# A stack of four graph layers on one core: where the selection matrices are built, and on which engine

## The chip, the cores and the metric

The kernel runs on one core of a Trainium2 chip. A core has a matrix engine (TensorE, PE in the profile), a vector engine (VectorE, DVE), a scalar engine (ScalarE, ACT), GpSimd (POOL), and a queue engine (SyncE, SP) that here only issues transfers. Each engine works through its own instructions in order; they meet through semaphores. The metric is the device time of one execution, in microseconds (us).

## The reference

128 nodes with 512 features, 4096 edges (`src`, `dst`). Four layers in a row, each on `h = relu(layernorm(x))`, each added to `x`:

```
L0: attention over the adjacency mask, 8 heads, then an MLP 512 -> 2048 -> 512
L1: x0, x1 = lin(h)                         # 4 planes of 128
    tpw = radial MLP of the edge features   # 4096 x 4 x 128 path weights
    s = x[sender]; p1 = w1*s0*y0; p2 = w2*s0*y1..3; p3 = w3*s1*y0; p4 = w4*(s1 . y)
    segment_sum over the receiver, then an output lin
L2: rst = (1+eps) h + segment_sum(h[src]);  MLP 512 -> 1024 -> 512, + h
L3: relu(h W1 + b1) W2 + b2, plus its segment_sum over the edges
```

The edge stage of L1 (gather of the sender's rows, messages, scatter to the receiver) is done with matrices of zeros and ones: a sender matrix `gsel` (node x edge) that gathers, and a receiver matrix `oh` (edge x node) that scatters, 128 x 128 for each of 32 chunks of 128 edges.

## The kernel before, in words

Everything is written out by hand: each engine has one list of instructions, and their order in the code is their order on the chip. Four stages matter here.

Attention (about 28 to 50 us). VectorE scales the softmax rows (`prob`, L674), then copies the transposed rows (`probT`, L677), adds `oT` (L680) and, when the projection is done (`proj_mm`), forms `xr` (L686), its statistics and, after GpSimd's power (`root(3)`, L321), the normalised `zn` (L577). Between these, TensorE makes the path weights `tpw` chunk by chunk into four banks (`paths`, L857 and L858) and ScalarE copies them out (`tpw_out`, L402). After `zn` TensorE transposes it, and ScalarE (`xn_out`, L408) and VectorE (L698) write the transposed `hT` that starts the MLP.

MLP (about 55 to 81 us): TensorE L970 and L952 to L954, 16 blocks.

Third norm (about 81 to 94 us): residual and statistics on VectorE, `root(4)` on GpSimd, then `nscale` (L725), the path weights of chunk 26 (L590, L591), the rounded halves `xup_hi` and `xup_lo` (L728, L729) that the gather multiplies, and `times_y0` (L596), a product with y0 over `tpw` for the chunks that have not had it yet. Chunks 21 to 25 get it from GpSimd (L362).

Edge loop (about 93 to 156 us): for a chunk, TensorE gathers (L1000, L1001), ScalarE copies one product and scales the receiver matrix three times (`tdot` L466, `ysel` L474), VectorE does five operations (`messages`, L739 to L749), ScalarE rounds (`ac_hi`, L480), GpSimd subtracts (`ac_lo`, L369), and TensorE scatters (L1009 to L1019). The scatter of a chunk is issued three chunks after its gather.

GpSimd's list sets much of the order. After its part of the narrow (bf16) receiver matrices `ohd` it waits for the third variance (`root(3)`), adds `xr` to the residual `xs` (L341), then builds the 32 wide (fp32r) receiver matrices `oh` by comparison (L345), 16 sender matrices by comparison with a broadcast row of sender numbers `src_i` (L352), and only then comes to `root(4)`, the five `times_y0`, and the loop. The other 16 sender matrices are built inside the loop, two for every three chunks. The rows `src_i` come by two transfers of 1 MB: the first behind the weights `w1` and `w2`, the second after the MLP's first product.

On-chip memory is laid out by hand too, with tiles that lie over others that are no longer used. `oh` lies over `wv` and `wout`, so it can be written only when these have been multiplied (`v_mm`, `proj_mm`).

Of the kernel before, what the change touches and what calls it, by code (L numbers as in the profile page):

```python
# [6 lines left out]
D = 512  # L7
DB = D // 128
E = 4096
EC = E // 128  # L10
# [6 lines left out]
F0B = F0 // 128  # L17
# [15 lines left out]
Y0_POOL = 5  # L33
# [11 lines left out]
def gnn_stack(nc, x_d, cols_d, idx_d, srow_d, feat_d, wm23_d, w4_d, brow_d, b31_d,  # L45
# [5 lines left out]
    with ctx:  # L51
# [20 lines left out]
        l2w1 = at("l2w1", o_wqk, [128, DB, F2], f32)  # L72
# [45 lines left out]
        hid0 = [at(f"hid0_{i}", o_wqk + i * 512, [128, 128], f32) for i in range(4)]  # L118
        hid0_hi = [at(f"hid0_hi{i}", o_wqk + (4 + i) * 512, [128, 128], f32r) for i in range(4)]
        hid0_lo = [at(f"hid0_lo{i}", o_wqk + (8 + i) * 512, [128, 128], f32r) for i in range(4)]  # L120
        assert 4 * 128 * (F0B + EC // 2) <= 4 * DB * 2 * D


        o_src = (o_wqk + 4 * 128 * F0B, o_w1)
# [7 lines left out]
        ohd = at("ohd", o_w2 + EC * 256, [128, EC, 128], bf16)  # L132

        o = o_w1 + 4 * 128 * (EC // 2)
# [4 lines left out]
        assert o <= o_w2  # L139
# [33 lines left out]
        hn = sb("hn", [128, D], f32)  # L173
        zn = sb("zn", [128, D], f32)
# [54 lines left out]
        y0_in, y0_pool = sem("y0_in"), sem("y0_pool")  # L229
# [18 lines left out]
        y0_by_pool = tuple(c for c in range(T_MLP, EC) if c not in by_dve)[:Y0_POOL]  # L248
        y0_early, y0_late = (tuple(c for c in cs if c not in by_dve + y0_by_pool)
# [19 lines left out]
        def _(sp):  # L269
# [12 lines left out]
            sp.dma_start(b31[:, :], b31_d.partition_broadcast(128)).then_inc(in_small, 16)  # L282
            sp.wait_ge(rad_mm, 12)
# [23 lines left out]
        def _(pool):  # L307
# [28 lines left out]
            pool.tensor_tensor(xs[:, :], xs[:, :], brow[:, 1, :], ALU.add).then_inc(hb_ready, 1)  # L336
            root(3)

# [3 lines left out]

            pool.wait_ge(proj_mm, 1)
            for c in range(EC):
                pool.tensor_scalar(oh[:, c, :], iota_row[:, :], end_f[:, 1, c:c + 1], None,  # L345
                                   ALU.is_equal).then_inc(oh_ready, 1)


            def select(c):

                g, i = divmod(c, EC // 2)
                pool.tensor_scalar(gsel[g][:, i, :], src_i[g][:, i * 128:(i + 1) * 128], iota_p[:, :], None,  # L352
                                   ALU.is_equal).then_inc(gsel_ready, 1)

            pool.wait_ge(in_srow[0], 16)
            for c in range(EC // 2):
                select(c)
            root(4)

            for c in y0_by_pool:  # L360
                pool.wait_ge(*taken(c))
                pool.tensor_scalar(tpw[:, c, 128:384], tpw[:, c, 128:384], cols[:, C_Y + 4 * c:C_Y + 4 * c + 1], None,  # L362
                                   ALU.mult).then_inc(y0_pool, 1)
            pool.wait_ge(in_srow[1], 16)
            for c in range(EC):

                b = c % UNROLL
# [4 lines left out]
                if c % 3 < 2 and EC // 2 + c // 3 * 2 + c % 3 < EC:  # L372
                    select(EC // 2 + c // 3 * 2 + c % 3)
# [793 lines left out]
```

## Time and profile before

| what | us |
|---|---|
| median of 3 runs (190.67 to 191.17) | 190.86 |
| span of the profiled execution | 187.9 |
| what lies around the span (median minus span; the page gives no other time of the profiled execution) | 3.0 |
| TensorE busy | 171.4 (91%) |
| VectorE busy | 143.0 (76%) |
| ScalarE busy | 119.7 (64%) |
| GpSimd busy | 110.9 (59%) |

The page gives the busy time of each engine, which is an average over stages with different limits. What an edit is worth is read from the timeline of its own stage: a row gives the start, the duration, the engine, the line, the tiles, and in brackets how long the engine stood idle before the instruction and what released it.

### The profile page before, as it was taken

How to read it: one execution, taken by the hardware profiler on the slowest of the kernel's cores; microseconds unless marked ns; L12 is line 12 of the kernel's file. 1: busy time of each engine (PE TensorE's matmuls, PEld its weight loads, DVE VectorE, ACT ScalarE, POOL GpSimd, SP SyncE). 2: the span in 40 equal slices, each digit the busy share in tenths (PEclk: the TensorE clock that was granted, in tenths of full speed). 3: DMA queues.
4: the chain of work that ended last, by engine and by line, in shares of the span. 5: the costliest groups of instructions: out<-in, count | busy, mean ns of one | idle time of the engine just before them, and what ended most of it. 6: DMA issues, size and time to landing. Idle time of an engine off the chain costs nothing. (4 is left out here: it accounts for less than half of the span.)

```text
span 187.9 us, 3375 instructions
## 1 busy us (share of the span) xinstructions
PE 171.4 (91%) x937; PEld 129.5 (69%) x939; DVE 143.0 (76%) x392; ACT 119.7 (64%) x308; POOL 110.9 (59%) x132
## 2 busy tenths in 40 slices
PE   7999996999989999994679699999999998699994
PEld 2344795767669999983547477777777766389962
DVE  0699998922397988770789899999999975796351
ACT  2345880756379777665298599999999951077300
POOL 2179200000099999999959599999997770730010
PEclk9958999699999999999699999999999999999998
DMA  6999204999940000060000000099200000000001
GB/s 112 423 411 405 54 3 129 424 424 429 417 192 2 0 3 0 0 228 0 0 0 2 0 0 0 14 356 425 101 0 0 3 0 0 0 3 2 0 0 56
DMA packets 4011, 21.70 MB, mean 115 GB/s; under 512 B 717, under 2 KB 1485, under 8 KB 2062
## 3 DMA queue, kind: packets, MB, share of 16 engines
q1 hardware_dynamic: 3822, 21.26, 29.1%
q10 hardware_dynamic: 176, 0.27, 0.6%
q8 instruction: 7, 0.11, 0.2%
q14 instruction: 6, 0.05, 0.1%
HBM read 21.27 MB, written 0.26 MB: 115 GB/s over the span
## 5 line engine op out<-in xcount | busy, mean ns | idle before, releaser
L369 POOL TENSOR_TENSOR ac_lo<-prod,ac_hi 128x512 fp32r<-128x512 f32 x32 | 41.0, 1282 | 10.4 <-ACT ac_hi L480 10.4
L321 POOL TENSOR_TENSOR rstd<-ve,neghalf 128x1 f32<-128x1 f32 x6 | 3.8, 634 | 57.6 <-DVE ve L544 57.6
L474 ACT ACTIVATE ysel<-oh,cols 128x128 f32 (+1 forms) x96 | 31.3, 393 | 0.0
L1009 PE MATMUL bank<-ysel,prod 128*128 128x384 f32 x64 | 26.0, 487 | 1.9 <-DVE prod L749 1.9
L402 ACT ACTIVATE tpw<-bank 128x512 f32<-128x512 f32 x29 | 15.5, 612 | 18.6 <-PE bank L858 18.6
L345 POOL TENSOR_SCALAR oh<-iota_row,end_f 128x128 fp32r<-128x128 f32 x32 | 26.7, 852 | 0.0
L480 ACT ACTIVATE ac_hi<-prod 128x512 fp32r<-128x512 f32 x32 | 20.1, 628 | 5.5 <-DVE prod L746 3.9
L352 POOL TENSOR_SCALAR gsel<-src_i,iota_p 128x128 fp32r<-128x128 int32 x32 | 19.9, 630 | 0.0
L857 PE MATMUL bank<-w4hi,stk 128*128 128x512 f32 x32 | 15.6, 486 | 4.3 <-DVE tpw L591 4.3
L1011 PEld LDWEIGHTS bank<-oh,prod 128*128 128x128 f32 x64 | 12.1, 189 | 8.5
L746 DVE TENSOR_TENSOR prod<-bank,tpw 128x384 f32<-128x384 f32 x32 | 17.4, 543 | 0.0
L749 DVE TENSOR_TENSOR prod<-tdot,tpw 128x128 f32<-128x128 f32 x32 | 17.3, 539 | 0.0
L970 PE MATMUL bank<-hT,w 128*128 128x128 f32 x128 | 16.6, 275 | 0.2 <-issue 0.2
L970 PEld LDWEIGHTS bank<-hT,w 128*128 128x128 f32 x128 | 15.5, 191 | 0.6 <-ACT hT L408 0.6
L1009 PEld LDWEIGHTS bank<-ysel,prod 128*128 128x128 f32 x64 | 11.8, 188 | 5.2 <-issue 1.6
L1016 PE MATMUL bank<-ac_hi,oh 128*128 128x512 f32 x32 | 15.2, 476 | 0.0
L1019 PE MATMUL bank<-ac_lo,oh 128*128 128x512 f32 x32 | 13.3, 415 | 1.1 <-POOL ac_lo L369 1.0
L858 PE MATMUL bank<-w4lo,stk 128*128 128x512 f32 x32 | 13.9, 435 | 0.0
L395 ACT ACTIVATE hid<-bank 128x512 f32<-128x512 f32 x12 | 7.2, 597 | 9.7 <-PE bank L841 5.6
L1000 PE MATMUL bank<-xup_hi,gsel 128*128 128x512 f32 x32 | 13.1, 411 | 0.0
L741 DVE TENSOR_TENSOR prod<-bank,tpw 128x256 f32<-128x256 f32 x32 | 13.1, 409 | 0.0
L1001 PE MATMUL bank<-xup_lo,gsel 128*128 128x512 f32 x32 | 13.0, 405 | 0.0
(172 smaller groups left out, 421.6 us busy)
## 6 DMA issues: line engine op xcount, KB each, us to landing
w<-in_w SPq DMA_DIRECT2D x8, 1024.0 KB, 11.9
l2w<-in_l2w SPq DMA_DIRECT2D x2, 2048.0 KB, 9.8
wqk<-in_wqk SPq DMA_DIRECT2D x1, 2048.0 KB, 9.0
src_i<-in_srow SPq DMA_DIRECT2D x2, 1024.0 KB, 13.3
wv<-in_wv SPq DMA_DIRECT2D x1, 1024.0 KB, 11.1
wout<-in_wout SPq DMA_DIRECT2D x1, 1024.0 KB, 14.5
brow<-in_brow SPq DMA_DIRECT2D x1, 768.0 KB, 12.5
xs<-in_x SPq DMA_DIRECT2D x1, 256.0 KB, 4.7
```

The source lines that it names most:

```text
L345: pool.tensor_scalar(oh[:, c, :], iota_row[:, :], end_f[:, 1, c:c + 1], None, ALU.is_equal).then_inc(oh_ready, 1)
L352: pool.tensor_scalar(gsel[g][:, i, :], src_i[g][:, i * 128:(i + 1) * 128], iota_p[:, :], None, ALU.is_equal).then_inc(gsel_ready, 1)
L369: pool.tensor_tensor(ac_lo[b][:, :], prod[b][:, 1:5, :].rearrange("p q u -> p (q u)"), ac_hi[b][:, :], ALU.subtract).then_inc(ac_left, 1)
L402: act.activation(tpw[:, c, :], P[4 + c % 4][:, :], ACT.Copy, scale=PATH_SCALE).then_inc(tpw_act, 1)
L474: last = act.activation(ysel[k][:, m, :], one, ACT.Copy, scale=y_of(c, m + 1))
L480: act.activation(ac_hi[k][:, :], prod[k][:, 1:5, :].rearrange("p q u -> p (q u)"), ACT.Copy).then_inc(ac_rounded, 1)
L746: dve.tensor_tensor(p[:, 2:5, :], g[:, 128:512].rearrange("p (m u) -> p m u", m=3), w[:, 2:3, :].broadcast_to([128, 3, 128]), ALU.mult).th ...
L749: dve.tensor_tensor(p[:, 5, :], t[:, :], w[:, 3, :], ALU.mult).then_inc(prod_ready, 1)
L857: pe.matmul(P[4 + c % 4][:, :], h, w4hi[:, :], start=True, stop=False)
L970: last = pe.matmul(P[f % 3][:, 0:128], w1[:, f // 4, j, f % 4 * 128:(f % 4 + 1) * 128], hT[:, j, :], start=j == 0, stop=j == DB - 1, skip_ ...
L1009: pe.matmul(P[7][:, 0:384], p[:, 0, :], ysel[k][:, :, :].rearrange("p m n -> p (m n)"), start=first, stop=last, skip_group_check=True)
L1016: pe.matmul(P[6][:, :], oh[:, c, :], ac_hi[k][:, :], start=first, stop=False, skip_group_check=True)
```

## The change

Five things are altered together.

1. The sender matrices: VectorE builds all 32 in two comparisons of 2048 columns, in place over `src_i`, after the softmax rows and ahead of the copy of `probT`. GpSimd builds none.
2. The receiver matrices: GpSimd copies the narrow `ohd` to the wide `oh` in eight pieces of four chunks. Four wait for `v_mm`, two for `proj_mm`; the last two come behind `root(3)` and wait for `zn`. ScalarE waits for all eight before it writes `tpw` chunk 16, since `ohd` now lies over chunks 16 to 19; TensorE waits for the same count ahead of the edge loop.
3. The residual add of `xr` moves behind the last two pieces, just ahead of `root(4)`.
4. `times_y0` of chunks 21 to 25 goes from GpSimd to VectorE.
5. Both `src_i` transfers are issued when the query and key products are done, ahead of `w1` and `w2`. `l2w1` gets its own place in the second half of `w1` and is fetched after the MLP's first product instead of half-way through the edge loop. The MLP's small tiles `hid0` move to other homes.

```
-        l2w1 = at("l2w1", o_wqk, [128, DB, F2], f32)
...
-        o_src = (o_wqk + 4 * 128 * F0B, o_w1)
+        o_src = (o_wqk, o_wqk + 4 * E // 2)
...
-        ohd = at("ohd", o_w2 + EC * 256, [128, EC, 128], bf16)
+        ohd = at("ohd", o_tpw + 16 * chunk_bytes, [128, EC, 128], bf16)
+        l2w1 = at("l2w1", o_w1 + 4 * 128 * (EC), [128, DB, F2], f32)
...
+            sp.wait_ge(qk_mm, 2)
+            for g in range(2):
+                sp.dma_start(src_i[g][:, :], srow_d[g * E // 2:(g + 1) * E // 2].partition_broadcast(128))\
+                  .then_inc(in_srow[g], 16)
             sp.wait_ge(rad_mm, 12)
...
+            def widen(parts):
+                n = EC // OH_PARTS
+                for k in parts:
+                    pool.tensor_copy(oh[:, k * n:(k + 1) * n, :], ohd[:, k * n:(k + 1) * n, :]).then_inc(oh_ready, 1)
...
-            act.wait_ge(oh_ready, EC)
...
+            for g in range(2):
+                dve.wait_ge(in_srow[g], 16)
+                dve.tensor_scalar(gsel[g][:, :, :].rearrange("p c e -> p (c e)"), src_i[g][:, :], iota_p[:, :], None,
+                                  ALU.is_equal).then_inc(gsel_ready, 1)
             dve.wait_ge(probT_mm, 1)
...
-                pe.wait_ge(gsel_ready, c + 1)
+                pe.wait_ge(gsel_ready, c // (EC // 2) + 1)
```

GpSimd's list from the second bias add to the first subtraction of the edge loop, before:

```order
L336 TENSOR_TENSOR xs<-xs,brow 128x512
L321 TENSOR_TENSOR rstd<-ve,neghalf 128x1
L341 TENSOR_TENSOR xs<-xs,xr 128x512
L345 TENSOR_SCALAR oh<-iota_row,end_f 128x128 x32
L352 TENSOR_SCALAR gsel_111<-src_i_109,iota_p 128x128 x16
L321 TENSOR_TENSOR rstd<-ve,neghalf 128x1
L362 TENSOR_SCALAR tpw<-tpw,cols 128x256 x5
L369 TENSOR_TENSOR ac_lo_136<-prod_128,ac_hi_132 128x512
```

The same piece of GpSimd's list now, with the waits:

```order
L335 TENSOR_TENSOR xs<-xs,brow 128x512
L341 CAST oh<-ohd 128x512 [waits v_mm,onehots_pool,onehots]
L341 CAST oh<-ohd 128x512 x3
L341 CAST oh<-ohd 128x512 [waits proj_mm]
L341 CAST oh<-ohd 128x512
L320 TENSOR_TENSOR rstd<-ve,neghalf 128x1 [waits var_ready]
L341 CAST oh<-ohd 128x512 [waits h_ready]
L341 CAST oh<-ohd 128x512
L355 TENSOR_TENSOR xs<-xs,xr 128x512 [waits hb_ready,xr_ready]
L320 TENSOR_TENSOR rstd<-ve,neghalf 128x1 [waits var_ready]
L362 TENSOR_TENSOR ac_lo_124<-prod_116,ac_hi_120 128x512 [waits ac_rounded]
```

Between the two powers there stood 49 instructions and now stand three; ahead of the first one stand six copies that were not there.

ScalarE's list around the copies of the path weights and the second norm's `hT`, now:

```order
L426 ACTIVATE probT<-bank 128x512 [waits probT_mm]
L392 ACTIVATE tpw<-bank 128x512 [waits tpw_mm] x8
L392 ACTIVATE tpw<-bank 128x512 [waits tpw_mm,oh_ready]
L398 ACTIVATE hT<-bank,cols 128x128 [waits hT_ready]
L398 ACTIVATE hT<-bank,cols 128x128
```

Before, nine path weight copies stood there with no wait for `oh_ready`; the ninth now carries it, and `hT` is behind it.

VectorE's list from the scaled softmax rows on, now (`gsel_98` and `gsel_99` are the two halves):

```order
L665 TENSOR_SCALAR prob<-prob,srec 128x128 x3
L669 TENSOR_SCALAR gsel_98<-src_i_96,iota_p 128x2048 [waits in_srow_0]
L669 TENSOR_SCALAR gsel_99<-src_i_97,iota_p 128x2048 [waits in_srow_1]
L672 COPY probT<-bank 128x512 [waits probT_mm]
L675 TENSOR_TENSOR oT<-bank,cols 128x512 [waits o_mm]
```

The two rows in the middle are new. Ahead of the edge loop VectorE has eight `times_y0` where it had three.

## Rows read from the trace of the kernel before

**Rows 1.** The page: granted TensorE clock and transfer rate in 40 slices.

```profile
PEclk9958999699999999999699999999999999999998
...
GB/s 112 423 411 405 54 3 129 424 424 429 417 192 2 0 3 0 0 228 0 0 0 2 0 0 0 14 356 425 101 0 0 3 0 0 0 3 2 0 0 56
```

**Rows 2.** Timeline of VectorE, 82 to 105 us: start us, duration us, instruction.

```profile
82.62 0.15 DVE L544 TENSOR_SCALAR ve<-mv 128x1 f32<-128x1 f32 x1
...
89.98 0.15 DVE L725 TENSOR_SCALAR nscale<-rstd 128x1 f32<-128x1 f32 x1 [5.56 <-POOL rstd L321]
...
91.68 0.75 DVE L729 SCALAR_TENSOR_TENSOR xup_lo<-bank,nscale,xup_hi 128x512 fp32r<-128x512 f32 x1
92.34 1.40 DVE L596 TENSOR_SCALAR tpw<-tpw,cols 128x256 f32<-128x256 f32 x3
94.48 0.35 DVE L739 SCALAR_TENSOR_TENSOR tdot<-bank,cols,tdot 128x128 f32<-128x128 f32 x1 [0.74 <-ACT tdot L466]
...
101.79 1.70 DVE L596 TENSOR_SCALAR tpw<-tpw,cols 128x256 f32<-128x256 f32 x2
```

**Rows 3.** Timeline of GpSimd, 50 to 95 us.

```profile
51.27 0.57 POOL L321 TENSOR_TENSOR rstd<-ve,neghalf 128x1 f32<-128x1 f32 x1 [31.26 <-DVE ve L544]
51.81 1.29 POOL L341 TENSOR_TENSOR xs<-xs,xr 128x512 f32<-128x512 f32 x1
...
79.76 9.66 POOL L352 TENSOR_SCALAR gsel<-src_i,iota_p 128x128 fp32r<-128x128 int32 x16
89.38 0.56 POOL L321 TENSOR_TENSOR rstd<-ve,neghalf 128x1 f32<-128x1 f32 x1
```

**Rows 4.** Timeline of TensorE: queries and keys, MLP, lift, restart, two gathers.

```profile
20.45 7.31 PE L888 MATMUL bank<-hT,wqk 128*128 128x128 f32 x64
...
55.19 2.92 PE L970 MATMUL bank<-hT,w 128*128 128x128 f32 x24 [0.16 <-issue]
...
84.73 1.05 PE L990 MATMUL bank<-wup,hT 128*128 128x128 f32 x8
...
91.04 0.80 PE L857 MATMUL bank<-w4hi,stk 128*128 128x512 f32 x1 [4.33 <-DVE tpw L591]
...
120.47 0.40 PE L1000 MATMUL bank<-xup_hi,gsel 128*128 128x512 f32 x1
...
122.26 0.40 PE L1000 MATMUL bank<-xup_hi,gsel 128*128 128x512 f32 x1
```

**Rows 5.** Timeline of VectorE, 38 to 54 us.

```profile
38.17 0.87 DVE L674 TENSOR_SCALAR prob<-prob,srec 128x128 f32<-128x128 f32 x4
42.39 0.69 DVE L677 COPY probT<-bank 128x512 f32<-128x512 f32 x1 [3.35 <-PE bank L919]
...
49.37 0.69 DVE L686 TENSOR_TENSOR xr<-bank,un 128x512 f32<-128x512 f32 x1 [3.88 <-PE bank L936]
...
51.88 1.51 DVE L577 TENSOR_SCALAR zn<-xr,mv,rstd 128x512 f32<-128x512 f32 x1 [0.68 <-POOL rstd L321]
```

**Rows 6.** Groups by line and form, VectorE: count, busy us, mean ns of one.

```profile
L692 DVE TENSOR_TENSOR w_lo<-w,w_hi 128x512 fp32r<-128x512 f32 x16 | 11.3, 703 | 2.1 <-ACT w_hi L457 1.9
...
L710 DVE TENSOR_TENSOR hid_lo<-hid,hid_hi 128x128 fp32r<-128x128 f32 x16 | 4.5, 283 | 2.1 <-ACT hid_hi L448 2.1
...
L550 DVE TENSOR_SCALAR hn<-xs,mv 128x512 f32<-128x512 f32 x1 | 0.5, 475 | 0.0
```

**Rows 7.** Groups by line and form, GpSimd.

```profile
L379 POOL TENSOR_SCALAR un<-hn,rstd 128x512 f32<-128x512 f32 x1 | 1.6, 1571 | 0.0
```

**Rows 8.** Timeline of ScalarE, 54 to 56 us.

```profile
54.14 0.80 ACT L408 ACTIVATE hT<-bank,cols 128x128 f32<-128x128 f32 x2 [1.26 <-PE bank L835]
54.84 2.05 ACT L402 ACTIVATE tpw<-bank 128x512 f32<-128x512 f32 x4
```

**Rows 9.** The line L345 by itself: shortest, median, longest of its 32 comparisons, ns.

```profile
L345 POOL TENSOR_SCALAR oh<-iota_row,end_f x32: 595/830/1201, 53.1 to 79.2; 128x128 fp32r<-128x128 f32 x32
```

**Rows 10.** The line L749 by itself.

```profile
L749 DVE TENSOR_TENSOR prod<-tdot,tpw x32: 281/600/802, 95.8 to 153.4; 128x128 f32<-128x128 f32 x32
```

More of the change, by code:

```diff
@@ L32 @@
 POOL_OH = 10
-Y0_POOL = 5
+OH_PARTS = 8
 WARM = 12
@@ L115, in gnn_stack @@
         l2w2_lo = at("l2w2_lo", o_tpw, [128, F2B, D], f32r)
[L118 to L121, printed above, removed]
-        o_src = (o_wqk + 4 * 128 * F0B, o_w1)
+        o_src = (o_wqk, o_wqk + 4 * E // 2)
         src_i = [at(f"src_i{g}", o_src[g], [128, E // 2], i32) for g in range(2)]
@@ L138, in gnn_stack @@
         o += UNROLL * 512
-        assert o <= o_w2
+        assert o <= o_w1 + 4 * 128 * EC
         xup_hi = at("xup_hi", o_w2, [128, D], f32r)
@@ L173, in gnn_stack @@
         hn = sb("hn", [128, D], f32)
+        o_zn = cursor[0]
         zn = sb("zn", [128, D], f32)
@@ L182, in gnn_stack @@
         rstd = sb("rstd", [128, 1], f32)
+        o_vn = cursor[0]
         vn = sb("vn", [128, D], f32)
@@ L186, in gnn_stack @@
         srec = sb("srec", [128, H], f32)
+        o_oT = cursor[0]
         oT = sb("oT", [128, DB, 128], f32)
+        hid0 = [at(f"hid0_{i}", o_vn + i * 512, [128, 128], f32) for i in range(4)]
+        hid0_hi = [at(f"hid0_hi{i}", o_oT + i * 512, [128, 128], f32r) for i in range(4)]
+        hid0_lo = [at(f"hid0_lo{i}", o_zn + i * 512, [128, 128], f32r) for i in range(4)]
         r3 = sb("r3", [128, F3 + 1], f32)
@@ L247, in gnn_stack @@
         y0_on_the_way = tuple(c for c in by_dve if c >= T_MLP)
-        y0_by_pool = tuple(c for c in range(T_MLP, EC) if c not in by_dve)[:Y0_POOL]
-        y0_early, y0_late = (tuple(c for c in cs if c not in by_dve + y0_by_pool)
+        y0_early, y0_late = (tuple(c for c in cs if c not in by_dve)
                              for cs in (range(T_MLP, T_LIFT + 2), range(T_LIFT + 2, EC)))
@@ L336, in _ @@
             pool.tensor_tensor(xs[:, :], xs[:, :], brow[:, 1, :], ALU.add).then_inc(hb_ready, 1)
+            def widen(parts):
+                n = EC // OH_PARTS
+                for k in parts:
+                    pool.tensor_copy(oh[:, k * n:(k + 1) * n, :], ohd[:, k * n:(k + 1) * n, :]).then_inc(oh_ready, 1)
+            pool.wait_ge(onehots, 2 * EC - POOL_OH)
+            pool.wait_ge(onehots_pool, POOL_OH)
+            pool.wait_ge(v_mm, 1)
+            widen(range(OH_PARTS // 2))
+            pool.wait_ge(proj_mm, 1)
+            widen(range(OH_PARTS // 2, OH_PARTS - 2))
             root(3)
+            pool.wait_ge(h_ready, 3)
+            widen(range(OH_PARTS - 2, OH_PARTS))
             pool.wait_ge(xr_ready, 1)
@@ L341, in _ @@
             pool.tensor_tensor(xs[:, :], xs[:, :], xr[:, :], ALU.add).then_inc(hb_ready, 1)
[L343 to L357, printed above, removed]
-            root(4)
[L360 to L364, printed above, removed]
+            root(4)
             for c in range(EC):
@@ L370, in _ @@
                                    ALU.subtract).then_inc(ac_left, 1)
-                if c % 3 < 2 and EC // 2 + c // 3 * 2 + c % 3 < EC:
-                    select(EC // 2 + c // 3 * 2 + c % 3)
             root(5)
@@ L436, in _ @@
             act.activation(probT[:, 4:8, :], P[1][:, :], ACT.Copy).then_inc(probT_act, 1)
-            tpw_out(range(T_SOFT, T_NORM2 - 2))
+            tpw_out(range(T_SOFT, 16))
+            act.wait_ge(oh_ready, OH_PARTS)
+            tpw_out(range(16, T_NORM2 - 2))
             act.wait_ge(hT_ready, 2)
@@ L759, in _ @@
             dve.wait_ge(tpw_dve, len(by_dve))
[L760 to L761 removed]
+            dve.wait_ge(y0_in, EC - len(y0_on_the_way))
             with dve.Fori(1, EC // UNROLL) as i:
@@ L1020, in scatter @@
                           skip_group_check=True).then_inc(scattered, 1)
-            pe.wait_ge(oh_ready, EC)
+            pe.wait_ge(oh_ready, OH_PARTS)
             for c in range(EC + LAG):
```

11 lines of the change are left out of this document (2 added, 9 removed).

## The prediction, made before the result was known

> **What bounds the kernel now.** I read the page first, then the timelines of the stages that the edits touch, engine by engine, then the groups for durations. The page says that TensorE is busy most of the time, but the slices of its clock show two places where the engine ran at the lower level (slices 8 and 20, digits 6) [rows 1]; the second lies at 89 to 94 us. There the timeline of VectorE shows one wait: `nscale` stands idle 5.56 us for GpSimd's power [rows 2]. The variance it is made of was ready at 82.62 + 0.15 = 82.77 us; the power starts at 89.38, the instant GpSimd has finished its comparisons [rows 3]. So GpSimd's queue, not its operation, is what ends last between 84.4 and 90 us: TensorE idles 4.33 us for it, and runs its next matrices slower (0.80 us for the first) [rows 4]. Elsewhere the bound is another. In the MLP and in the settled edge loop TensorE follows its own pace: gathers start at 120.47 and 122.26, 1.79 us a chunk [rows 4]. VectorE is nearly as full there, since `prod` L749 takes 0.28 us free and 0.60 in the median [rows 10]. In attention the chain is TensorE to VectorE to GpSimd and back [rows 5, 3].
>
> **The third norm (the gain).** Now GpSimd is idle when the variance comes. The power takes 0.57 us, so it is there by 83.5, ahead of VectorE's copy of `hT`. What is late next is the lift: it ends at 84.73 + 1.05 = 85.78 [rows 4]. Then `xup_lo` takes 0.75 [rows 2] and `xup_hi`, as wide, the same, with a little overlap: from 85.85 to 87.3. Behind it stand eight `times_y0`, not three. The three took 1.40 us beside GpSimd's own five [rows 2], 0.47 each; with GpSimd idle I take 0.37, since the 256 columns must be less than the 0.475 of 512 columns at the same rate [rows 6]. 8 × 0.37 = 2.96: the first `tdot` starts at 90.25, before 94.48. ScalarE's copy of the first product is no longer the last: path weights 30 and 31 and the first gather are four and two matrices of 0.23 us behind 86.5, so it is there by 88.6. Gain 94.48 − 90.25 = **4.2 us** (with 0.47 each 3.4). The five products that move are already in it.
>
> **The loop.** No comparison stands between GpSimd's subtractions. While TensorE sets the pace that gives nothing, but in the first four chunks VectorE has the lead and L749 waits until GpSimd's subtraction ends; two of these subtractions started about 0.35 us late behind a comparison. I take **0.7 us**. Below, nothing. Above: the loop's start to end is about 61.5 us, TensorE's own pace is 28 × 1.79 plus four scatters of about 1.33 and the first 1.8, 57 us; the waits in its start-up that could go are about 2.4 us, the rest is the drain. So 0 to 2.4. The pair of late `times_y0` (1.70 us) stays, blocked by a subtraction [rows 2].
>
> **VectorE's two comparisons.** They start at 38.17 + 0.87 = 39.05, and `probT` starts at 42.39 after 3.35 us of idle time [rows 5]: that is the cover. The trace has no operation so wide. `hid_lo` and `w_lo` (one element a cycle) give 0.42 us for 384 columns more, 1.09 ns each and 0.14 fixed [rows 6]. At that rate 2048 columns take 2.4 us, two 4.8, which is 1.4 too long. `hn`, one tensor input in SBUF as here, has 512 columns in 0.475 [rows 6], and (0.475 − 0.14) × 4 + 0.14 = 1.5 or, at half the one-a-cycle slope, 1.3. Two take 2.6 to 3.0: covered. GpSimd's first copy starts at 40.0 and may come between them, up to one copy (0.9 below). I take a delay of **0.3 us**, between 0 and 1.4. All of it shifts the chain, as TensorE waits for `probT` with some 0.1 us to spare.
>
> [...]
>
> **The eight copies.** Their cost t is not in the trace. Nearest: one-input L345 over 128 columns, 0.595 shortest, 0.830 median beside a busy VectorE [rows 9]; one-input 512 columns L379, 1.571 [rows 7]; two-input 512 columns L341, 1.29 [rows 3]. A plain copy has no arithmetic, so I put it between 0.3 (below the 128-column comparison) and 1.57, and take 0.9. Four run from 40.0 to about 45, in GpSimd's idle time. Two start at 49.4, when the projection is done (VectorE's `xr` starts at 49.37 [rows 5]), and end at 49.4 + 1.8 = 51.2; the variance comes at 51.2, so the power still starts at 51.27 and is not delayed. `zn` took 1.51 us because GpSimd's residual add (51.81 to 53.10) ran beside it [rows 5, 3]; that add has moved, so `zn` ends at 51.88 + 0.48 = 52.36 instead of 53.39.
>
> The last two copies begin then, and VectorE's `w2_hi` and `w2_lo` run beside them; L345 took a quarter microsecond more than its shortest in such company [rows 9], so I add 0.5 (0 to 1.1) for both: 52.41 + 1.8 + 0.5 = 54.7. Only then ScalarE writes chunk 16 (a quarter of 2.05, 0.51) and, behind it, `hT` (0.80) [rows 8], ready at 56.0. Before, `hT` was ready at 54.94 and the MLP started 0.25 later, at 55.19 [rows 4]. Now 56.27: **1.1 us later**. In general 0.9 us less t costs 1.8 less here, more t costs 2 for each up to 0.94 and 4 for each beyond, as the power is then late too. The earlier `zn` is worth nothing beyond this: ScalarE's wait is last.
>
> By the Trainium skill (GPSIMD Engine Reference, Performance versus the Vector engine) a one-input loop over 512 elements took 0.769 us, and two inputs share one read port at about 2.6 cycles an element; the 1.29 us of L341 agrees with the second. With 0.77 the MLP would start 0.8 us late and the sum be 187.0.
>
> **At nothing.** The transfers: queries and keys are done at 27.8 [rows 4]; the 2.1 MB of `src_i` need 5 us at the 424 GB/s of the full slices and 9 at the 228 of the slice in which one of them ran alone, which it may not have filled [rows 1]. With about 2 us to the first byte they land between 35 and 39, ahead of 39.05. `w1` and `w2` come up to 6 us later; 8 MB at 425 GB/s then end near 56 instead of 52, with `w2`'s first quarter by 49, and the MLP takes its last parts near 70. `l2w1` is fetched earlier into idle queues. The residual add and the new homes touch no chain. If the transfers were late, each microsecond past 39.5 would shift `probT` by one.
>
> **Sum.** −4.2 − 0.7 + 0.3 + 1.1 = −3.5. Span 187.9 − 3.5 = 184.4; with 3.0 around it **187.4 us**, against the median of 190.86.
>
> **The rivals.**
> - *The comparisons run at one element a cycle.* 2 × 2.4 us instead of the cover: delay 1.4, not 0.3. For it: int32 input, no such row. Against: nothing in the form of the instruction differs from `hn`. 188.5.
> - *More is freed.* A copy takes 0.5 us, ScalarE's wait ends before it matters and the MLP starts 0.3 late; the loop's start-up loses 1.7 us of its waits. For it: TensorE's pace is 57 us against 61.5. 185.6.
> - *The new wait eats the gain.* t near 1.4: power 0.9 late, MLP start 3.1 late, delay 0.5 at `probT`, loop 0.7: −4.9 + 3.6 = −1.3 and, with TensorE idle 3 us before the MLP, its matrices start at the lower clock as at 91 us (0.80 for 0.40 [rows 4]), about 1.2. Net near 0: 190.8.
> - *Slower: ScalarE's wait for the copies at the second norm.* t = 1.57 like L379: power 1.3 late, then 3.1 for two copies plus 1.1 in VectorE's company: `hT` at 59.2, the MLP 4.3 late. With 1.2 at `probT` and 1.4 for the clock, which fell after 4.33 us of idle time in [rows 4], the cost is 6.9 against 4.9: 192.9. It decides from t near 1.4 on. For it: the only one-input row of 512 columns. Against: that row did arithmetic, beside VectorE.
>
> By the Trainium skill (SBUF — State Buffer, Who interferes with whom) the pair of ports that VectorE and GpSimd share is held for a whole instruction and the other blocks fully. Here the row of `zn` agrees, 1.51 us beside a two-input GpSimd operation; the comparisons L345, stretched by VectorE while its own operations kept 0.703 and 0.283 in the mean, show that one-input operations cost VectorE little. By the rule alone the second comparison would wait one whole copy, which stays inside the cover for t up to 0.9.
>
> **How the numbers follow.** Forecast 0.60 (own range 186.5 to 188.3), one element a cycle 0.10, more freed 0.12, gain eaten 0.08, slower 0.10. What a measurement of this kernel can tell from no change is about 0.3%, 0.57 us. The first three cases are faster, 0.82, and a third of "eaten" is too: faster 0.84; same 0.06; slower 0.10. The range of 8 in 10 takes in "more freed" with its lower bound and most of "eaten": 184.9 to 190.4.
>
> **What would show it.** Right: GpSimd's power starts within 0.2 us of the variance at the third norm; first `tdot` about 4.2 less 1.4 us earlier, near 91.7; `hT` of the second norm ends behind chunk 16, released by the copies; MLP starts near 56.5; TensorE's chunk stays 1.79. Wrong: a comparison of more than 1.7 us, `probT` released by VectorE's own queue past 42.8, a copy above 1.2 us, a clock digit of 6 near 56 us, or a loop shorter than 60 us from first `tdot` to last scatter.

## The result, and the profile after

The changed kernel took **183.38 us** in the median (181.65 to 184.41, 4 runs), the kernel before 190.88 (190.67 to 191.17) beside it: ratio 0.9586, 95% interval 0.9536 to 0.9637. Ratios here and below are taken over executions within 1.5% of the fastest of their kernel, medians over all of them. It is faster, as forecast, but by 7.5 us and not by 3.5, and the time lies below the whole range.

The profiled execution took 181.65 us, its span 179.9. The page's clock and transfer rows answer to [rows 1]:

```profile
PEclk9957999999999999999999999999999999999999
...
GB/s 124 430 411 405 98 4 257 404 432 435 410 392 7 0 4 0 0 91 374 7 0 2 2 226 244 0 0 0 0 0 0 4 0 2 0 4 0 0 0 58
```

The digit 6 at 89 to 94 us is gone, and so is that of slice 8. The second has nothing to do with the change: slice 8 is low again in every other trace of the changed kernel and its variants. (The 5 of slice 3, which the prediction passes over, stands in both rows, ahead of every edit.) VectorE's timeline, which answers to [rows 5] and [rows 2] (start us, duration us, instruction; in brackets the idle time before it and what ended it):

```profile
38.08 3.19 DVE L669 TENSOR_SCALAR gsel<-src_i,iota_p 128x2048 fp32r<-128x2048 int32 x2
41.19 0.67 DVE L672 COPY probT<-bank 128x512 f32<-128x512 f32 x1
...
48.09 0.69 DVE L681 TENSOR_TENSOR xr<-bank,un 128x512 f32<-128x512 f32 x1 [3.86 <-PE bank L930]
...
50.60 0.55 DVE L568 TENSOR_SCALAR zn<-xr,mv,rstd 128x512 f32<-128x512 f32 x1 [0.69 <-POOL rstd L320]
...
81.89 0.15 DVE L535 TENSOR_SCALAR ve<-mv 128x1 f32<-128x1 f32 x1
...
85.86 0.75 DVE L724 SCALAR_TENSOR_TENSOR xup_lo<-bank,nscale,xup_hi 128x512 fp32r<-128x512 f32 x1
86.53 2.18 DVE L587 TENSOR_SCALAR tpw<-tpw,cols 128x256 f32<-128x256 f32 x8
88.63 0.34 DVE L734 SCALAR_TENSOR_TENSOR tdot<-bank,cols,tdot 128x128 f32<-128x128 f32 x1
...
95.61 0.60 DVE L587 TENSOR_SCALAR tpw<-tpw,cols 128x256 f32<-128x256 f32 x2
```

From the variance of the third norm (the `ve` at 81.89) to the first `tdot` it is 6.74 us, where [rows 2] give 94.48 − 82.62 = 11.86. The pair of late products takes 0.60, where it took 1.70. GpSimd, answering to [rows 3]:

```profile
38.01 4.28 POOL L341 CAST oh<-ohd 128x512 fp32r<-128x512 bf16 x4 [18.59 <-PE bank L905]
48.12 1.18 POOL L341 CAST oh<-ohd 128x512 fp32r<-128x512 bf16 x2 [5.82 <-PE bank L930]
49.99 0.57 POOL L320 TENSOR_TENSOR rstd<-ve,neghalf 128x1 f32<-128x1 f32 x1 [0.70 <-DVE ve L535]
51.21 1.75 POOL L341 CAST oh<-ohd 128x512 fp32r<-128x512 bf16 x2 [0.65 <-DVE zn L568]
52.94 1.27 POOL L355 TENSOR_TENSOR xs<-xs,xr 128x512 f32<-128x512 f32 x1
82.12 0.72 POOL L320 TENSOR_TENSOR rstd<-ve,neghalf 128x1 f32<-128x1 f32 x1 [27.91 <-DVE ve L535]
```

The power comes 0.23 us after the variance begins and has nothing ahead of it. Two copies in a row, beside VectorE's `xr`, take 1.18, so 0.59 each. ScalarE at the second norm, answering to [rows 8], and TensorE, answering to [rows 4]:

```profile
53.00 0.60 ACT L392 ACTIVATE tpw<-bank 128x512 f32<-128x512 f32 x1 [1.90 <-POOL oh L341]
53.50 0.80 ACT L398 ACTIVATE hT<-bank,cols 128x128 f32<-128x128 f32 x2
```

```profile
54.35 2.94 PE L964 MATMUL bank<-hT,w 128*128 128x128 f32 x24
...
83.99 1.05 PE L984 MATMUL bank<-wup,hT 128*128 128x128 f32 x8
...
118.49 0.40 PE L994 MATMUL bank<-xup_hi,gsel 128*128 128x512 f32 x1
...
120.28 0.40 PE L994 MATMUL bank<-xup_hi,gsel 128*128 128x512 f32 x1
```

The forecast wait is there: ScalarE stands 1.90 us for the last copies, and `hT` comes behind chunk 16. A chunk of the settled loop still costs 1.79 us.

**Five stages.** A span mixes the change with what varies between two executions of one kernel. I therefore cut each trace at the starts of six instructions that all kernels have: the first score matrices on TensorE, `xr`, the third `ve`, the first `tdot`, the fourth `ve`, and the last on VectorE. Here and in the expectations the "third `ve`" is the variance of the third norm, the one that `root(4)` takes, and the "fourth" is the one behind the edge loop; the variance ahead of `root(3)` is an earlier one. In us:

| kernel | scores to xr | xr to ve 3 | ve 3 to tdot | tdot to ve 4 | ve 4 to end |
|---|---|---|---|---|---|
| before | 18.12 | 33.25 | 11.86 | 66.35 | 24.05 |
| before, again | 18.09 | 33.25 | 11.86 | 66.37 | 24.05 |
| changed | 17.44 | 33.80 | 6.74 | 64.14 | 24.03 |
| changed, again | 18.12 | 33.79 | 6.75 | 64.82 | 25.14 |
| changed, third | 18.13 | 33.78 | 6.75 | 64.16 | 24.03 |

The stages repeat to 0.02 us, except that now and then one is 0.7 to 2 us longer (here and in the traces below; in the traces below only the stage that an edit aims at changes otherwise). Where it is, the page shows TensorE's clock below 9 in it; 17.44 is the one first stage without. The change is therefore worth +0.54, −5.11, −2.21 and −0.02: **−6.8 us**. The other 1.2 us of the 8.0 between the two first spans are the first column (0.68) and the start (the first statistics on `xs` began at 4.83 instead of 5.41). The start varies between executions of one kernel: 5.41 and 4.79 in two of the kernel before, 4.59 to 4.83 in the three of the changed one. So does the first column in the changed kernel (17.44 to 18.13).

### The profile page after: what moved, and what is told of

Its sections match the earlier page's. It is cut to its first block, busy times and chain, and to the rows that moved or that the text cites. A ratio compares the mean times of both kernels' runs of the same rounds, so it can differ in the third digit from the quotient of the medians.

```text
span 179.9 us, 3321 instructions
## 1 busy us (share of the span) xinstructions
PE 167.7 (93%) x937; PEld 127.0 (71%) x939; DVE 142.8 (79%) x399; ACT 119.3 (66%) x308; POOL 68.3 (38%) x71
## 4 chain that ended last, share of the span: by engine, by line
PE 70%; DVE 20%; ACT 4%; POOL 2%; issue 2%; DVEq 0%; POOLq 0%
PE bank L1003 10%; PE bank L964 8%; PE bank L839 5%; PE bank L1013 4%; PE bank L1010 3%; PE bank L946 3%; PE bank L1005 3%; PE bank L947 3%; PE bank L994 3%; PE bank L948 3%; PE bank L995 3%; PE bank L867 3%; PE bank L1063 2%; PE bank L835 2%; PE bank L930 2%
## 5 line engine op out<-in xcount | busy, mean ns | idle before, releaser
L341 POOL CAST oh<-ohd 128x512 fp32r<-128x512 bf16 x8 | 7.2, 935 | 25.1 <-PE bank L905 18.6
L744 DVE TENSOR_TENSOR prod<-tdot,tpw 128x128 f32<-128x128 f32 x32 | 16.4, 511 | 0.0
L851 PE MATMUL bank<-w4hi,stk 128*128 128x512 f32 x32 | 14.1, 439 | 1.0 <-ACT tpw L392 1.0
L687 DVE TENSOR_TENSOR w_lo<-w,w_hi 128x512 fp32r<-128x512 f32 x16 | 11.3, 709 | 3.7 <-ACT w_hi L449 3.6
L1013 PE MATMUL bank<-ac_lo,oh 128*128 128x512 f32 x32 | 12.8, 401 | 0.8 <-POOL ac_lo L362 0.8
L852 PE MATMUL bank<-w4lo,stk 128*128 128x512 f32 x32 | 12.6, 392 | 0.0
```

What stands on the lines that cost most here:

```text
L744: dve.tensor_tensor(p[:, 5, :], t[:, :], w[:, 3, :], ALU.mult).then_inc(prod_ready, 1)
L1013: pe.matmul(P[6][:, :], oh[:, c, :], ac_lo[k][:, :], start=False, stop=last, skip_group_check=True).then_inc(scattered, 1)
```

## The experiments

My theory behind the result: the stall at the third norm and GpSimd's comparisons inside the loop each cost more than I had put down, since VectorE's instructions beside an idle GpSimd are shorter than the rows of before could show. The rival: the surplus over 3.5 us is the luck of one execution.

**The two kernels again** (no edit).

> The kernel before once more: how far two executions of one kernel stand apart up to the scores (31.25 us before, 30.65 after in the first traces) and in the clock of slice 8. Theory A (execution): some of its traces have the clock high there, and the span then comes near 186.5. Theory B (change): 187.9 again with the clock low, the same start of the scores within 0.1 us. The rest of the trace is to repeat within 0.2 us by stage: variance to first tdot 11.7, loop 61.6.

> The changed kernel once more, beside the others of this call. The first trace was 8.0 us shorter than that of before, of which 1.3 us lay ahead of the first edit on the path: the input arrived 0.6 us earlier, and TensorE's clock did not fall between 32 and 36 us. Theory A, that this part is a matter of the execution and not of the change: a second trace shows slice 8 at the lower clock, and a span of 181 to 182 us. Theory B, that the early transfers or the copies bring it: the clock stays high there again, span near 180.

Measured: before 190.47 in the median, ratio 1.0039 (0.9991 to 1.0086); changed 183.19, ratio 0.9654 (0.9574 to 0.9733). The start of the scores, 31.25 in the first trace of before, is 30.64 here, as in the changed kernel (30.42 to 30.65). The clock rows of the second and third execution of the changed kernel:

```profile
PEclk9999999699999999999969999999999999889999
```

```profile
PEclk9958999699999999999999999999999999999998
```

The low digits move from one execution to the next, and with them the stage that is longer (digits 88 at 155 to 164 us: last stage 25.14 for 24.03). Slice 8 is low again in both, as the first theory has it. So luck accounts for 1.2 us of the spans, not for the −6.8.

**The stall given back.** Ten copies of 512 columns between tiles that nobody needs, ahead of the fourth power:

```
+            pool.wait_ge(var_ready, 4)
+            for n in range(10):
...
+                t = (zn[:, :], vn[:, :], oT[:, :, :].rearrange("p a b -> p (a b)"))[n % 3]
+                pool.tensor_copy(t, brow[:, 2, :]).then_inc(extra, 1)
             root(4)
```

> The changed kernel with ten copies of 512 fp32 columns on GpSimd between the third variance and its power, about 6 us of extra work at 0.6 each. My theory (the stall of the third norm is worth about 5 us, the larger part of the gain): 5 to 6 us slower than the changed kernel, the clock at the lower level at the restart, first tdot 5 to 6 us later. Rival (most of the gain is in the loop, and VectorE would have waited for the gather anyway): under 3 us slower.

Measured: 188.09, 4.9 above the changed kernel's 183.19; ratio to the kernel before 0.9918 (0.9867 to 0.9968). VectorE there:

```profile
89.05 0.15 DVE L727 TENSOR_SCALAR nscale<-rstd 128x1 f32<-128x1 f32 x1 [4.78 <-POOL rstd L321]
...
90.74 0.75 DVE L731 SCALAR_TENSOR_TENSOR xup_lo<-bank,nscale,xup_hi 128x512 fp32r<-128x512 f32 x1
91.41 2.19 DVE L594 TENSOR_SCALAR tpw<-tpw,cols 128x256 f32<-128x256 f32 x8
93.51 0.35 DVE L741 SCALAR_TENSOR_TENSOR tdot<-bank,cols,tdot 128x128 f32<-128x128 f32 x1
```

Third `ve` to `tdot` is 11.05, 4.30 more than in the changed kernel, where 5 to 6 was expected: the power comes 5.78 later, but most of the difference is hidden, since in the changed kernel VectorE takes up `rstd` only 0.76 after it is ready and then waits 0.47 for the lift. TensorE's clock between `xup_lo` and the first `tdot` is at 0.52. Every other stage is as in the changed kernel: 33.78, 64.15, 24.03. The wait in GpSimd's queue makes most of this stage's gain, and nothing else moves with it.

**The comparisons back in the loop, into a scratch tile.** Sixteen of 128 columns between the subtractions, as before the change:

```
                                    ALU.subtract).then_inc(ac_left, 1)
+                n = c // 3 * 2 + c % 3
+                if c % 3 < 2 and n < EC // 2:
...
+                    pool.tensor_scalar(zn[:, n % 4 * 128:n % 4 * 128 + 128], iota_row[:, :], iota_p[:, :], None,
+                                       ALU.is_equal).then_inc(extra, 1)
```

> The changed kernel with sixteen 128-column comparisons put back between GpSimd's subtractions, two for three chunks, into a tile that nothing reads. My theory: what the loop gained over my 0.7 us (2.2 us in the traces) came mostly from the pair of late times_y0, 2.2 us before and 1.1 now, which a comparison ahead of the subtraction had pushed under it; with the comparisons back the loop from first tdot to the copy of msg is 61 us or more, 1.5 to 2.2 longer. Rival (the loop runs at TensorE's pace of 1.79 us whatever GpSimd does): 0 to 0.5 us longer.

Measured: 184.69, ratio 0.974 (0.9677 to 0.9804). The loop stage went from 64.14 to 66.30, all but 0.05 of the way back to before. VectorE at the late pair, the second product of the pair by itself, and GpSimd:

```profile
98.08 1.70 DVE L594 TENSOR_SCALAR tpw<-tpw,cols 128x256 f32<-128x256 f32 x2
100.31 0.35 DVE L741 SCALAR_TENSOR_TENSOR tdot<-bank,cols,tdot 128x128 f32<-128x128 f32 x1 [0.53 <-DVE tpw L594]
```

```profile
98.34 1.43 DVE L594 TENSOR_SCALAR tpw<-tpw,cols 128x256 f32<-128x256 f32 x1
```

```profile
96.73 1.28 POOL L363 TENSOR_TENSOR ac_lo<-prod,ac_hi 128x512 fp32r<-128x512 f32 x1
98.35 1.27 POOL L363 TENSOR_TENSOR ac_lo<-prod,ac_hi 128x512 fp32r<-128x512 f32 x1 [0.34 <-ACT ac_hi L479]
```

In the changed kernel the same two instructions, second product and subtraction, are:

```profile
95.88 0.34 DVE L587 TENSOR_SCALAR tpw<-tpw,cols 128x256 f32<-128x256 f32 x1
```

```profile
95.91 1.44 POOL L362 TENSOR_TENSOR ac_lo<-prod,ac_hi 128x512 fp32r<-128x512 f32 x1 [0.37 <-ACT ac_hi L472]
```

The two meet in both kernels, and almost at the same moment. With comparisons in the loop (four traces: this one, two of the kernel before, and the next run) the subtraction starts within 0.01 us of the second product, and the product is held up, 1.43 to 1.44 us. Without them (the other ten) it starts 0.03 to 0.06 behind, the product is through in 0.34, and the subtraction is the one held up (1.41 to 1.45 for 1.28). What releases this subtraction is ScalarE's rounding in both, not a comparison; the comparisons act on it only through what comes earlier. So half of the loop's gain, 1.08 us, hangs on a shift of a few hundredths of a microsecond. It fell the same way in all 14 traces, but it could not have been read from durations.

The other 1.1 us lie in the chunks around the pair. VectorE's last product of a chunk (L744 in the changed kernel) accounts for 0.8 of it: 32 of them take 17.19 us here and 16.36 in the changed kernel. What the comparisons cost is therefore time that VectorE is held up. That the moment of each subtraction does this, and not GpSimd's busy time as such, is argued from these rows; no run separates the two.

**The products with y0 alone.** The kernel before with `Y0_POOL = 0`: VectorE makes the five of chunks 21 to 25 too, nothing else changes.

> The kernel before with only one part of the change: the five late products with y0 are made by VectorE instead of GpSimd; the selections by GpSimd, beside the loop and ahead of root(4), stay. Before: third ve to first tdot 11.86 (three products in 1.40), first tdot to fourth ve 66.35 to 66.37 (late pair 1.70). Theory A (what slows the loop is GpSimd's selections, which push its ac_lo onto VectorE's instructions between SBUF tiles; the stall is root(4) in GpSimd's queue): third ve to tdot 12.5 to 12.8 (eight products in about 2.2), the loop 66.2 to 66.5 with the late pair at 1.70, the time 0.6 to 0.9 us above before. Rival B (GpSimd's y0 products were what made VectorE's slow): the loop falls to about 64.2 and the pair to 0.6, the time 1.2 to 1.6 below before.

Measured: 189.26, ratio 0.9981 (0.9934 to 1.0027); stages 33.23, 11.82, 66.36.

```profile
92.04 2.18 DVE L596 TENSOR_SCALAR tpw<-tpw,cols 128x256 f32<-128x256 f32 x8
94.14 0.34 DVE L739 SCALAR_TENSOR_TENSOR tdot<-bank,cols,tdot 128x128 f32<-128x128 f32 x1
...
101.44 1.70 DVE L596 TENSOR_SCALAR tpw<-tpw,cols 128x256 f32<-128x256 f32 x2
```

The loop is at 66.36 and the pair at 1.70, so the rival is out. But the stage did not grow to 12.5 to 12.8 either, as my own theory had it. Five more products cost nothing there, because in the kernel before the three were done 0.74 ahead of the first `tdot`, which waited for ScalarE's copy of TensorE's first product [rows 2]. From `xup_lo` to the first `tdot` the mean clock was 0.52 in the kernel before and is 1.00 in the changed kernel (rows of stretches: from:to and length us, then busy us of each engine and, behind POOL, the clock):

```profile
91.70:94.50 2.80, 2.80 (x8) 2.21 (x7) 2.06 (x5) 1.69 (x4) 2.80 (x4) 0.52 0.00 0
```

```profile
85.90:88.60 2.70, 2.70 (x13) 1.90 (x11) 2.70 (x9) 2.70 (x9) 0.00 (x0) 1.00 0.02 6
```

**The residual add at its old place**, behind the third power and ahead of the last two copies:

```
             root(3)
-            pool.wait_ge(h_ready, 3)
-            widen(range(OH_PARTS - 2, OH_PARTS))
-
             pool.wait_ge(xr_ready, 1)
             pool.wait_ge(hb_ready, 2)
             pool.tensor_tensor(xs[:, :], xs[:, :], xr[:, :], ALU.add).then_inc(hb_ready, 1)
+            pool.wait_ge(h_ready, 3)
+            widen(range(OH_PARTS - 2, OH_PARTS))
+
             root(4)
```

> The changed kernel with the residual add moved back to where it stood (GpSimd, right behind root(3) and ahead of the last two copies). In the changed kernel zn took 0.55 us with GpSimd idle, the copies ended at 53.0 and the MLP began 6.26 us after xr; from xr to the third ve it was 33.79 to 33.80. Theory A (the new place is worth something: a two-input GpSimd instruction holds up VectorE's zn and delays the last copies for which ScalarE waits): zn takes 1.5 us again, the last copy ends 1.3 later, xr to third ve becomes 34.9 to 35.2, the time rises by 1.0 to 1.4 us against the changed kernel. Rival B (ScalarE's wait is no longer the one that ends last, so the place is worth nothing): zn 1.5, but xr to third ve 33.8 to 34.1 and the time within 0.3 us.

Measured: 185.35, ratio 0.9802 (0.9713 to 0.9892). VectorE, GpSimd:

```profile
52.60 1.50 DVE L568 TENSOR_SCALAR zn<-xr,mv,rstd 128x512 f32<-128x512 f32 x1 [0.69 <-POOL rstd L320]
```

```profile
52.53 1.29 POOL L352 TENSOR_TENSOR xs<-xs,xr 128x512 f32<-128x512 f32 x1
54.17 1.75 POOL L341 CAST oh<-ohd 128x512 fp32r<-128x512 bf16 x2 [0.35 <-DVE zn L568]
```

`zn` takes 1.50 for 0.55, and `xr` to third `ve` becomes 34.74 for 33.79 (34.9 to 35.2 was expected): the same 0.95, us for us, since the last copies wait for `zn` and ScalarE for them. The time rose by more than this one stage: the clock was low for longer in this execution (scores to `xr` 19.46, loop 64.79). It is the stage that shows what the place is worth, not the median.

**The second comparison behind `oT`.**

```
-            for g in range(2):
-                dve.wait_ge(in_srow[g], 16)
...
+            dve.wait_ge(in_srow[0], 16)
+            dve.tensor_scalar(gsel[0][:, :, :].rearrange("p c e -> p (c e)"), src_i[0][:, :], iota_p[:, :], None,
+                              ALU.is_equal).then_inc(gsel_ready, 1)
             dve.wait_ge(probT_mm, 1)
...
+            dve.wait_ge(in_srow[1], 16)
+            dve.tensor_scalar(gsel[1][:, :, :].rearrange("p c e -> p (c e)"), src_i[1][:, :], iota_p[:, :], None,
+                              ALU.is_equal).then_inc(gsel_ready, 1)
             tpw_out(range(T_ATTN, T_PROJ))
```

> The changed kernel with the second of the two long comparisons moved on VectorE from ahead of the copy of probT to behind the copies of oT, into the 3.9 us that VectorE stands idle for the projection. Theory A (the second comparison is what made TensorE wait 0.8 us for probT): probT is copied some 0.8 to 1.5 us sooner, scores to xr falls from 18.12 (with a clock dip in it) or 17.44 (without) to about 17.3 or 16.7, the time falls by 0.6 to 0.9 us. Rival B (the landing of src_i and not the comparisons sets probT, or the clock takes the gain back): scores to xr within 0.2 of 18.1 or 17.4, time the same.

Measured: 183.86, ratio 0.97 (0.9637 to 0.9764), scores to `xr` 18.09. VectorE:

```profile
38.69 1.28 DVE L668 TENSOR_SCALAR gsel<-src_i,iota_p 128x2048 fp32r<-128x2048 int32 x1
42.04 0.69 DVE L671 COPY probT<-bank 128x512 f32<-128x512 f32 x1 [2.08 <-PE bank L915]
...
45.06 1.27 DVE L678 TENSOR_SCALAR gsel<-src_i,iota_p 128x2048 fp32r<-128x2048 int32 x1
```

Rival B held: nothing gained. VectorE waits for TensorE here, with 2.08 us to spare. In the third trace of the changed kernel it waited too, 1.17 us behind both comparisons; in the second neither waited. Only where TensorE kept its clock, in the first trace of the changed kernel, did the comparisons reach past it (TensorE waited 0.82 us for `probT`). Whether the edit would gain in such an execution stays open, as its own trace has the low clock there. Alone one comparison takes 1.28 us; the 1.6 each in that trace hold GpSimd's copies beside them.

**ScalarE's wait cut into four**, one for each chunk, with `hT` behind the first:

```
             tpw_out(range(T_SOFT, 16))
-            act.wait_ge(oh_ready, OH_PARTS)
-            tpw_out(range(16, T_NORM2 - 2))
+            act.wait_ge(oh_ready, 2)
+            tpw_out(range(16, 17))
             act.wait_ge(hT_ready, 2)
             xn_out(C_LN2W, C_LN2B)
-            tpw_out(range(T_NORM2 - 2, T_MLP))
+            for c in (17, 18, 19):
+                act.wait_ge(oh_ready, 2 * (c - 15))
+                tpw_out(range(c, c + 1))
+            tpw_out(range(20, T_MLP))
```

> The changed kernel with ScalarE's one wait for all eight wide receiver copies cut into four, one per chunk, and with hT of the second norm made behind the first of them. In the changed kernel ScalarE stood 1.90 us until the last copy ended (53.0) and made hT behind it. Theory A (this wait is what starts the MLP 6.26 us after xr, against 5.82 before): the MLP starts 0.7 to 1.2 us sooner, xr to third ve 32.6 to 33.1 instead of 33.80, the time falls by 0.7 to 1.2. Rival B (VectorE's w_lo and the transposes of the norm end last, the wait only fills the same gap): xr to third ve 33.6 to 33.9, the time the same.

Measured: 182.70, ratio 0.9644 (0.958 to 0.9708). ScalarE:

```profile
49.70 3.05 ACT L392 ACTIVATE tpw<-bank 128x512 f32<-128x512 f32 x6 [3.27 <-PE bank L855]
53.35 0.81 ACT L398 ACTIVATE hT<-bank,cols 128x128 f32<-128x128 f32 x2 [0.61 <-PE bank L832]
```

Theory A: the MLP starts 5.15 us behind `xr`, not 6.26, and `xr` to third `ve` is 32.52, **1.28 less** (0.7 to 1.2 was expected). `hT` now waits for TensorE, not for the copies.

**Five of the early products on GpSimd**, behind the fourth power, where it stands idle for 7.9 us:

```
             root(4)
+            for c in y0_by_pool:
+                pool.wait_ge(*taken(c))
+                pool.tensor_scalar(tpw[:, c, 128:384], tpw[:, c, 128:384], cols[:, C_Y + 4 * c:C_Y + 4 * c + 1], None,
+                                   ALU.mult).then_inc(y0_pool, 1)
```

(`y0_by_pool` is chunks 21 to 25.)

> The changed kernel with five of its eight early products with y0 (chunks 21 to 25) made by GpSimd again, right behind root(4), where GpSimd stands idle for 7.9 us; VectorE makes three, as before the change. In the changed kernel the eight took 2.18 us on VectorE and third ve to first tdot is 6.74. Theory A (VectorE's eight products set the first tdot, since xup_lo to tdot is 2.77 and they fill 2.1 of it): VectorE's share falls to about 0.9 to 1.4, the first tdot comes 0.5 to 1.3 sooner, third ve to tdot 5.5 to 6.2, the time falls by 0.4 to 1.2. Rival B (ScalarE's tdot and TensorE's first gathers end at the same moment, as in the kernel before, where three products ended 0.74 us ahead of the first tdot; and GpSimd's products hold VectorE's back): third ve to tdot 6.5 to 6.9, the time within 0.3. Third possibility, a two-sided collision: GpSimd's five take 4.6 us from 82.8 and lie on VectorE's xup_lo and products, 7.0 or more, slower by 0.3 or more.

Measured: 182.03, ratio 0.9579 (0.9516 to 0.9642).

```profile
86.74 0.75 DVE L729 SCALAR_TENSOR_TENSOR xup_lo<-bank,nscale,xup_hi 128x512 fp32r<-128x512 f32 x1
87.41 1.24 DVE L592 TENSOR_SCALAR tpw<-tpw,cols 128x256 f32<-128x256 f32 x3
88.84 0.35 DVE L739 SCALAR_TENSOR_TENSOR tdot<-bank,cols,tdot 128x128 f32<-128x128 f32 x1 [0.20 <-ACT tdot L463]
```

Theory A, with 0.66 of the 0.5 to 1.3 it expected: the stage is 6.08 for 6.74. The next thing that VectorE waits for, ScalarE's first product, comes 0.20 us later.

**Both edits together**, in two runs, the second beside the changed kernel.

> The changed kernel with both ScalarE's wait for the wide matrices cut into four (which by itself brought xr to third ve from 33.80 to 32.52) and five of the early y0 products on GpSimd behind root(4). Theory A (the two gains stand in different stages and add up): xr to third ve 32.5, third ve to tdot 5.5 to 6.2, time 1.7 to 2.5 below the changed kernel, 181 to 182. Rival B (only the first holds): xr to third ve 32.5, third ve to tdot 6.5 to 6.9, time 1.0 to 1.5 below the changed kernel.

> The changed kernel once more, beside the best combination on the same chip. If the stages are as fixed as they were so far (xr to third ve 33.80, third ve to tdot 6.74, tdot to fourth ve 64.14 or one clock dip more), and only the moment of the dips in TensorE's clock varies, the median lies at 182.5 to 183.5 and the profile differs from the others by 0.6 to 1.6 us in one stage alone.

> The combination of the cut wait and the five y0 products on GpSimd once more. Theory A (the two stage gains, 1.28 and 0.66, add): 1.9 us below the changed kernel of the same call, 180.8 to 181.6. Rival B (TensorE's clock, which falls somewhere in each execution, gives part of it back): within 1.0 us of the changed kernel.

Measured: 181.50 in the first run, ratio 0.9531 (0.9453 to 0.9609). In the second 182.57 (180.37 to 183.68), ratio 0.9544 (0.9491 to 0.9597), beside 182.44 (181.78 to 183.00), ratio 0.9614 (0.9576 to 0.9652), for the changed kernel. The 181.50 is as expected, but in the second run, where 1.9 us less was expected, the median of all six executions is no lower than the changed kernel's. The stages add as theory A has it: 32.51 and 6.08, then 32.52 and 6.09, which is **1.94 us less** than the changed kernel. But both profiled executions had TensorE's clock down longer: scores to `xr` 19.73 and 20.17, the last stage 25.32 and 25.31. The first of these stages lies ahead of both edits. The clock row of the first of the two executions is

```profile
PEclk9969999589999999999999999999999999879999
```

The intervals of the ratios overlap, so the times don't separate the two kernels. The stages are shown to be shorter; that this always reaches the median is not, and whether it is chance that the last stage was long both times stays open (it was so once in three traces of the changed kernel).

## Why the prediction was wrong, step by step

At the third norm and in front of the MLP the mechanism was right and the size of a term was off. In the loop the mechanism itself failed in two sentences. By the stages, −3.5 us was forecast and −6.8 measured; the 3.3 between them are 0.9 at the third norm, 1.5 in the loop, 0.6 for the copies and 0.3 for `probT`.

- **Third norm: −4.2 forecast, −5.1 measured.** Everything up to the end of `xup_lo` came as worked out: 87.3 was forecast, and 86.61 + 0.73 (the change's trace has the variance 0.73 earlier) is 87.34. The size of one product failed: 0.37 was taken, 0.27 it is (2.18 for eight). One lasts 0.34 to 0.35 by itself, but the next begins 0.26 behind it. Eight times 0.10 is 0.8 of the 0.9 us that was missing. I had counted a whole duration for each. The three in [rows 2], 0.47 each, ran beside a busy GpSimd and so bounded it from above only.
- **Loop: −0.7 forecast, −2.2 measured**, near the upper bound of 2.4. This is the largest miss. The first sentence that failed is "The pair of late `times_y0` (1.70 us) stays, blocked by a subtraction". The pair, with the wait behind it, takes 1.13 for 2.22 (−1.08): without comparisons the subtraction starts a few hundredths later against it and no longer blocks it. The second is "While TensorE sets the pace that gives nothing". The first four chunks gave 0.33 (7.31 to 6.98), half of what I counted in them, and the other 0.8 came from the settled chunks, where I had put nothing. TensorE's gathers there start every 1.79 us in both kernels, but VectorE runs behind them, and the loop ends with VectorE: the last chunk's `tdot` starts 2.88 us behind its gather before and 2.18 in the changed kernel (2.92 with the comparisons put back). VectorE's L744 is 0.55 in the median for 0.60 in [rows 10]:

```profile
L744 DVE TENSOR_TENSOR prod<-tdot,tpw x32: 280/548/733, 89.9 to 145.3; 128x128 f32<-128x128 f32 x32
```

- **`probT`: +0.3 forecast, 0 or 0.8.** A comparison is 1.28 alone, just under my 1.3 to 1.5. The cover was there in the executions with a low clock and not in the one without. The rival "one element a cycle" (2.4) is out. By the Trainium skill (VectorE: DVE Perf Modes, The perf-mode tier table) a `tensor_scalar` of 2048 fp32 elements in SBUF takes 1.227 us. The 1.28 measured here, for int32 input, is close to it.
- **The copies: MLP start +1.1 forecast, +0.44 measured** (`xr` to third `ve` +0.54). The chain was the right one, wait by wait. t is 0.59, not 0.9; the two last took 1.75 in VectorE's company (2.3 was forecast), which by the prediction's own sum gives 0.55. The Trainium skill (GPSIMD Engine Reference, Performance versus the Vector engine) has 0.769 us for a tight loop over 512 elements; the copy measured here is faster than that. (With 0.77 for t the prediction's own sum gives 187.1; it has 187.0.)
- **`zn`: held.** 0.48 was forecast, 0.55 it is. The sum starts the last two copies when `zn` ends, so what the moved add is worth was inside the +1.1, and the run with the add at its old place shows it: 0.95 us, one for one.
- **Nothing for the transfers, nothing for the new homes:** held. Both `src_i` had landed at 34.42 in the first trace, 3.7 us ahead of the first comparison. The last stage is 24.03 for 24.05.
- **The frame of the sum.** I added 3.0 us between span and median. The profiled executions took 1.7 to 2.1 more than their spans, so some 1 us of the 3.0 must have been scatter between the profiled execution of before and the median, and I passed it on to the changed kernel. The terms close the account: 187.9 − 6.8 + 1.9 = 183.0, for 183.38 measured. The 0.3% (0.57 us) that I took for the smallest difference that can be told was too small beside executions of one kernel that differ by up to 2.5.
- **The rivals.** "More is freed" (185.6) had the two terms that turned out to matter, the fast copy and the shorter start of the loop, but kept 0.37 for the product and had no gain in the settled chunks. The two slower rivals fell with t = 0.59. The range fell short because it reached little further than that rival, although the favourable ends of several terms could occur together.

No forecast or rival had the low clock behind the stall as a term of the third norm. From `xup_lo` to the first `tdot` it was 2.80 us before (three products, matrices of 0.63 to 0.80 us), 2.77 in the changed kernel (eight products, 0.40), and 2.10 with three products and matrices of 0.40. I put the 0.7 us down to the clock. TensorE has four path weight matrices to do behind the stall before its first gather, and they ended at 92.91, behind `xup_lo` (92.43). At the 0.23 us a matrix of the full clock they would have ended at 91.96, by this estimate ahead of it. No run has the stall without the low clock, so this is argued and not shown. The five products that moved to VectorE filled the same 0.7 us; giving them to the now idle GpSimd got 0.66 back.

## What to carry to other kernels

Before an instruction in the shadow of another engine is called "blocked, and it stays", ask what sets the start of the blocking one: take away what stands ahead of it, and the collision may go. Where two instructions start within a few hundredths of a microsecond of each other, either may be the one held up, and the range needs both outcomes. Durations of instructions beside a busy neighbour are upper bounds once the neighbour falls idle, and both ends belong in the range. And a change is best read from stages between instructions that both kernels have: they repeated to 0.02 us here, while whole executions of one kernel differed by up to 2.5 (the kernel before, 188.66 to 191.16 on one chip).

## What the runs showed of the hardware

- Beside GpSimd's two-input subtraction VectorE's instructions between SBUF tiles are held up (L744, 0.28 free, up to 0.73), while those that read a PSUM bank are not. In the loop (97 to 150 us) these two have the same mean, 0.541 and 0.408 us in the changed kernel, 0.543 and 0.409 in the kernel before, where GpSimd is busy 46.2 of 53 us and not 36.5:

```profile
L741 DVE TENSOR_TENSOR prod<-bank,tpw 128x384 f32<-128x384 f32 x28 | 15.1, 541 | 0.0
...
L736 DVE TENSOR_TENSOR prod<-bank,tpw 128x256 f32<-128x256 f32 x28 | 11.4, 408 | 0.0
```

- The hold-up goes both ways. Two comparisons and four copies that met took 3.19 and 4.28 us; in the run with the second comparison moved they hardly met and took 2.55 (1.28 and 1.27) and 2.29. The subtraction beside the late pair took 1.44 for 1.28.
- GpSimd's copy of 512 bf16 columns to fp32r takes 0.57 to 0.59 us in a row of such copies and one of 512 fp32 columns 0.56 (the ten ahead of the fourth power), while its product with a scalar over as many fp32 columns takes 1.57 [rows 7]. At one width the kind of instruction makes a factor of more than two.
- TensorE's low clock comes at another place in each execution of one kernel, with 0.7 to 2 us lost in the stage it falls in. All four traces with the stall have low digits in slices 20 or 21 (88 to 98 us); of the ten without it two have low digits there.
